# Attention of a vision layer on one core: four batches in turn with selection matmuls, or one stream of slots with the heads passed through DRAM

## The chip, the cores and the metric

One core of a Trainium2 chip runs the whole program in one launch. The metric is the device time of one execution in microseconds (us). A slot, a piece and a head are units of this kernel and are explained below.

## The reference

The layer has three parts. A token mixer makes `h` from `x` (4 batches of 512 tokens, of which 256 features are used); a class token is put in front, so a batch has T = 513 rows. Differential attention with 16 heads follows, and then a routed feed-forward part. The change touches the first two.

```python
hidden = relu(x @ W0.T) * (x @ W1.T);  h = concat(cls, hidden @ Wo.T)
xn = layernorm(h)
q1, q2, k1, k2 = (xn @ W).reshape(B, T, 16, 16)      # for Wq1, Wq2, Wk1, Wk2
v = (xn @ Wv).reshape(B, T, 16, 32)
a1, a2 = softmax(causal(q1 @ k1.T / 4)), softmax(causal(q2 @ k2.T / 4))
y = (a1 - lam * a2) @ v
y = layernorm_per_head(y) * (1 - LAMBDA_INIT)
o = y.reshape(B, T, 512) @ Wc;  x2 = h + o           # then 64 experts, 8 per token, and a shared one
```

## The kernel before, in words

The first part of the program (lines 28 to 1063) makes `h` and `o` and stores them in DRAM; the second part (from line 1202) is the feed-forward part, and it is not touched.

**Slots.** The attention of one batch is 64 slots: head n = slot // 4, query block i = slot % 4 of 128 rows, with 128 (i + 1) keys. A slot goes through these steps, each on one engine. `scores` (TensorE, line 980) makes both score tiles in PSUM and adds the causal mask. VectorE takes the row maximum (line 765). ScalarE takes both exponentials (line 521). Four slots later VectorE combines the two into `pr` (line 776). Five slots later TensorE transposes it (`turn`, line 1001), VectorE or ScalarE copies it out of PSUM in the slot after that (lines 760 and 507), and seven slots later TensorE multiplies by the values (`values`, line 1012). Slots with c even go through VectorE's copy, odd ones through ScalarE's. `take_y` (line 694) reads a finished head. The score tiles have two places in PSUM, so `scores` of slot s waits for the exponentials of slot s - 2.

**Pieces.** Everything else is cut into pieces, each with a PSUM bank that the next user must wait for: `x`, `gu`, `to` (token mixer), `xh` (normalised rows), `qk` (projection of a group of four heads), `qkt` (the same for the 513th row), `v`, `tt`, `tv`, `ty` (attention of the 513th row), `yt`, `pc` (output projection). They belong to this batch, the one before or the one after. `schedule` (line 223) spreads them over the half slots by costs written by hand. The order of every engine is written out from this table: each engine runs its own loop `batch` over the slots, and batches 1 and 2 are one loop body.

**Heads.** A matmul in full fp32 is replaced for the scores by a product of high and low halves: `qk` leaves the queries and keys of four heads as two tiles `qs` and `ks` (high and low, type F32R). A head needs its 32 rows of these repeated in the pattern of `q4` and `k4`, four times 16 rows for each of two maps. That is the piece `rp`: two matmuls of 128x512 with the constant selection matrix `sel` for the queries and two for the keys, per head, then two ScalarE copies (line 474) and one VectorE copy (line 643) out of PSUM. There are 64 heads in four batches, so 256 such matmuls (line 916).

**Between batches.** A batch has 64 slots with scores and 7 more (`last_slot`, line 194) in which only the end of the pipeline runs. The scores of the 513th rows of the next batch (`tail_scores`, line 956, 32 matmuls in banks 0 and 1) stand in these 7 slots, and the first scores of the next batch wait for their exponential.

**SP's queue.** SyncE issues all DMAs of this part: the weights, the 2 MB of `x` per batch, the stores of `h` and `o`, and after the first `h` the clearing of `x_pages` for the second part (`empty_row`, line 331, eight DMAs of 3264 KB). Before the attention of batch 0 a `prologue` runs the token pieces and all `qk` pieces of that batch.

Of the kernel before, what the change touches and what calls it, by code (L numbers as in the profile page):

```python
# [27 lines left out]
def vit_layer(nc, x, cls_tok, W0, W1, Wo, Wq1, Wq2, Wk1, Wk2, Wv, Wc, lq1, lk1, lq2, lk2,  # L28
              router_w, correction_bias, up_w, down_w, shared_up_w, shared_down_w, out):
    B, S, D, E = x.shape  # L30
    P = 128
# [38 lines left out]
    ys = nc.dram_tensor("y_rows", [YR, D], F32, kind="Internal").ap()  # L70

# [11 lines left out]
    with ExitStack() as ctx:  # L83
# [3 lines left out]
        def sem(name):  # L87
# [8 lines left out]
        sel = sb("sel", [P, 2, 2, HG, P], F32R)  # L96
# [10 lines left out]
        lam_in = sb("lam_in", [P, 4, H, HS])  # L107
# [25 lines left out]
        q4 = sb("q4", [P, 2, 2, S], F32R)  # L133
        k4 = sb("k4", [P, 2, S], F32R)
        v = sb("v", [P, NR, H * VD])
# [34 lines left out]
            qk_ps hi_sb lo_sb qkt_ps qkt_hi qkt_lo qblk_sb v_ps v_sb rp_ps rpq_sb rpk_sb  # L170
# [5 lines left out]
         qk_ps, hi_sb, lo_sb, qkt_ps, qkt_hi, qkt_lo, qblk_sb, v_ps, v_sb, rp_ps, rpq_sb, rpk_sb,  # L176
# [3 lines left out]
         ) = (sem(n) for n in names)  # L180


        TP = 4
        YB = 6
        BG = 7
# [11 lines left out]
        NORM_Y = 3  # L197
# [4 lines left out]
        w1_raw = flat[:, EC * D:2 * EC * D].rearrange("p (c d) -> p c d", c=EC)  # L202
        wo_raw = flat[:, 2 * EC * D:2 * EC * D + DC * DE].rearrange("p (c d) -> p c d", c=DC)
# [19 lines left out]
        def schedule(first, last):  # L223


            at = [[] for _ in range(2 * (last_slot + 1))]
# [3 lines left out]
            free = [2 * sl + half for sl in range(TAIL_SLOT) for half in range(2)  # L230
                    if (sl % NQ, half) in ((0, 0), (0, 1), (1, 0), (2, 1)) and (sl < SLOTS or half == 1)]

            todo = [("v", i, 0, 4, 0) for i in range(NQ)]

            todo += [(kind, i, -1, {"yt": 1, "pc": 4}[kind], 2 * NORM_Y) for kind, i in projection_pieces]
            todo += [("v", NQ, 0, 4, 0), ("tt", 0, 0, 2, 0), ("tv", 0, 0, 10, 0), ("ty", 0, 0, 2, 0)]
            todo += [(kind, i, 1, {"x": 1, "gu": 4, "to": 4, "xh": 1, "qkt": 15}[kind], 0)
                     for kind, i in token_pieces()]

            todo += [("qk", j, 1, 4, 2 * (NQ * (HG * (j // 2 + 1) - 1) - 1)) for j in range(2 * NG)]  # L240
            total = sum(job[3] for job in todo)
            done = 0
            stats_from = 0
            for kind, i, t, share, first_half in todo:
                if kind == "xh":

                    first_half = stats_from + 2 * NQ
                pace = PACE * 2 * TAIL_SLOT * done / total
                k = min(f for f in free if f >= max(first_half, pace))
                free = [f for f in free if f > k]  # L250
                done += share
                if kind == "to":
                    stats_from = k
                if not (first and t < 0) and not (last and t > 0):
                    at[k].append((kind, i, t))
            if not last:
                at[2 * SLOTS].append(("rp", 0, 1))
                at[2 * SLOTS + 2].append(("rp", 1, 1))
            return at

        prologue = ([(k, i, 0) for k, i in token_pieces()] + [("qk", j, 0) for j in range(2 * NG)]
                    + [("rp", 0, 0), ("rp", 1, 0)])

        plan = schedule(False, False)
        slot_of = {piece: k // 2 for k, at_k in enumerate(plan) for piece in at_k}
        last_piece = [piece for at_k in plan for piece in at_k][-1]


        centre_slot = [0] + [NQ * HG * k + L_PV for k in range(1, NG)]
        centre_slot[0] = min(c for c in range(slot_of[("ty", 0, 0)] + 1, SLOTS)  # L270
                             if all(abs(c - other) >= NQ for other in centre_slot[1:]))

        turn_of = [sum(c < centre_slot[k] for c in centre_slot) for k in range(NG)] + [NG]
        norm_rows = [slot_of[("xh", i, 1)] - 1 for i in range(NR)]

        def bank_of(k):


            return {(0, 1): 1, (1, 1): 3}.get((k // 2 % NQ, k % 2), BG) if k < 2 * SLOTS else BG

# [8 lines left out]
        def left(kind, i, t):  # L289
# [3 lines left out]
                    "rp": ((rpq_sb, rpk_sb)[i % 2], t * H + (i // 2 + 1)),  # L293
# [8 lines left out]
        def _(sp):  # L302
# [16 lines left out]
            def store(b, ready, src, dst, done):  # L319
                for i in range(NR):  # L320

                    sp.wait_ge(ready, b * NR + (i + 1))
                    sp.dma_start(dst[bass.ds(b * T + P * i, rn[i]), :], src[0:rn[i], i, :]).then_inc(done, 16)


            sp.wait_ge(x_ps, DC)
            load_x(sp, 1)
# [23 lines left out]
        def _(pool):  # L351
# [42 lines left out]
            def batch(b, first, last):  # L394

                if not first:
                    head_scale(b - 1, NG)
# [672 lines left out]

    NTI = PAGES
# [774 lines left out]
```

## Time and profile before

| | us |
|---|---|
| median of 3 runs (lowest to highest) | 1528.19 (1526.72 to 1531.44) |
| the profiled execution: its time | 1542.45 |
| the profiled execution: span from first to last instruction | 1540.5 |
| mean granted TensorE clock of that execution | 0.853 |
| busy in the span: PE, DVE, ACT, POOL | 1209.7, 921.9, 760.2, 422.8 |

The profiled execution is 14.3 us longer than the median run. Its span lacks 1.95 us of its time, which lie around the program. A busy time is the time in which at least one instruction of the engine ran; TensorE's matmuls overlap, so a group's busy time is more than what it costs in a row of others.

### The profile page before, as it was taken

To read this page: it belongs to the slowest core of one execution; us is meant where nothing else is said; L and a number is where in the kernel's file an instruction comes from. 1 tells how busy PE (TensorE), PEld (TensorE's weight loads), DVE (VectorE), ACT (ScalarE), POOL (GpSimd) and SP (SyncE) were. 2 spreads that over 40 slices of the span, in tenths; PEclk is the share of its full clock that TensorE was granted. 3 is DMA by queue.
4 is the path that set the end of the run, shared out by engine and by line. 5 is a ranking of instruction groups with operands and counts; after the bars stand their busy time and mean duration, and the time that the engine had idled before them with its cause. 6 is when DMAs were issued, how large, how long until landed. Compare 5 with 4: busy or idle time off the path is not lost. (4 is left out here: it accounts for less than half of the span.)

```text
span 1540.5 us, 23811 instructions
## 1 busy us (share of the span) xinstructions
PE 1209.7 (79%) x6408; PEld 923.9 (60%) x6408; DVE 921.9 (60%) x2560; ACT 760.2 (49%) x2127; POOL 422.8 (27%) x436
## 2 busy tenths in 40 slices
PE   6889989899999899988898994754153499978771
PEld 5556776666776677776666773533132387766661
DVE  4347775665767566767559772888801144456667
ACT  2156554465545474546456651243131377766671
POOL 0000110101111101111102111177775276655551
PEclk9889978898969898969899766587676799999996
DMA  9893000002000000000000003822224755666555
GB/s 219 272 351 128 22 8 1 1 1 69 11 5 1 2 15 1 15 1 1 1 14 1 1 1 104 267 98 109 106 109 137 235 166 177 181 219 188 188 164 195
DMA packets 121336, 145.78 MB, mean 95 GB/s; under 512 B 28922, under 2 KB 108417, under 8 KB 119182
## 3 DMA queue, kind: packets, MB, share of 16 engines
q1 hardware_dynamic: 103306, 107.74, 23.1%
q0 software_dynamic: 15616, 34.72, 6.2%
q10 hardware_dynamic: 2312, 2.10, 0.4%
q8 instruction: 45, 0.74, 0.2%
q14 instruction: 57, 0.47, 0.1%
HBM read 76.78 MB, written 76.07 MB: 99 GB/s over the span
## 5 line engine op out<-in xcount | busy, mean ns | idle before, releaser
L521 ACT ACTIVATE pr<-ps,negm 128x128 f32<-128x128 f32 (+3 forms) x512 | 265.7, 525 | 197.2 <-DVE negm L765 195.8
L765 DVE TENSOR_REDUCE negm<-ps 128x2 f32<-128x256 f32 (+3 forms) x256 | 209.5, 820 | 103.9 <-PE ps L998 103.6
L1317 POOL DMA_INDIRECT y_rows<-x2t x192 | 190.2, 991 | 142.1 <-ACT x2t L1391 74.1
L390 POOL TENSOR_TENSOR ysq<-y 128x512 f32<-128x512 f32 (+1 forms) x20 | 20.8, 1038 | 757.6 <-DVE y L715 757.6
L1023 PEld LDWEIGHTS ps<-v,att_t 128*128 128x128 f32 x1280 | 198.5, 220 | 47.1 <-issue 34.6
L1023 PE MATMUL ps<-v,att_t 128*128 128x32 f32 x1280 | 198.2, 290 | 19.2 <-DVE yraw L697 15.3
L996 PE MATMUL ps<-k,q 128*128 128x128 f32 (+3 forms) x512 | 194.8, 440 | 12.8 <-ACT q L474 4.9
L1310 POOL DMA_INDIRECT x_pages<-wres,slot x136 | 131.5, 967 | 66.2 <-issue 36.5
L1382 ACT COPY hsh<-wres 128x512 f32 x192 | 118.8, 619 | 62.6 <-issue 60.0
L1008 PE MATMUL ps<-ident,pr 128*128 128x128 f32 x640 | 133.5, 311 | 17.1 <-DVE pr L776 17.1
L1798 PE MATMUL ps<-hsh,hid 128*128 128x256 f32 x384 | 129.9, 421 | 16.4 <-DVE hid L1644 12.6
L776 DVE SCALAR_TENSOR_TENSOR pr<-pr,coef 128x128 f32<-128x128 f32 (+3 forms) x256 | 139.3, 545 | 2.3
L1785 PE MATMUL ps<-ident,x2t 128*128 128x128 f32 x384 | 81.9, 297 | 69.7 <-DMA x2t<-x_pages 69.5
L996 PEld LDWEIGHTS ps<-k,q 128*128 128x128 f32 x512 | 112.1, 221 | 38.2 <-issue 20.2
L1639 DVE COPY x2t<-ps 128x256 f32<-128x256 f32 x192 | 80.8, 421 | 81.9 <-PE ps L1785 78.6
L1785 PEld LDWEIGHTS ps<-ident,x2t 128*128 128x128 f32 x384 | 72.3, 199 | 94.5 <-issue 55.0
L998 PE MATMUL ps<-causal,identb 128*128 128x128 bf16 x512 | 123.8, 247 | 0.0
L1792 PE MATMUL ps<-x2t,hsh 128*128 128x128 f32 x768 | 123.0, 285 | 0.1
L1644 DVE TENSOR_TENSOR hid<-x2t 128x128 f32<-128x128 f32 x192 | 56.2, 293 | 106.5 <-ACT x2t L1387 98.5
L1008 PEld LDWEIGHTS ps<-ident,pr 128*128 128x128 f32 x640 | 96.5, 185 | 21.6 <-DVE pr L776 21.1
L1792 PEld LDWEIGHTS ps<-x2t,hsh 128*128 128x128 f32 x768 | 107.8, 203 | 0.6 <-DVE x2t L1639 0.5
L521 ACT ACTIVATION_READ_ACCUMULATOR pr<-ps,negm 128x1 f32 x512 | 101.5, 198 | 0.0
(267 smaller groups left out, 2069.6 us busy)
## 6 DMA issues: line engine op xcount, KB each, us to landing
x_pages<-empty_row SPq DMA_DIRECT2D x8, 3264.0 KB, 25.4
x2t<-x_pages SPq DMA_DIRECT2D x192, 128.5 KB
xraw<-in_x_dram SPq DMA_DIRECT2D x4, 2048.0 KB, 9.2
wres<-in_L_ffn_up_w_dram SPq DMA_DIRECT2D x8, 1024.0 KB, 11.9
wres<-in_L_ffn_down_w_dram SPq DMA_DIRECT2D x8, 1024.0 KB, 12.2
wsh<-y_rows SPq DMA_DIRECT2D x6, 1024.0 KB, 5.3
work<-y_rows SPq DMA_DIRECT2D x6, 1024.0 KB
wres<-y_rows SPq DMA_DIRECT2D x4, 1024.0 KB, 9.0
```

What stands on the lines that cost most here:

```text
L521: e = nc.scalar.activation(pr[:, n % 2, m, po[i]:po[i] + nk], score_view(i)[:, m, :], ACT.Exp, bias=negm[:, n % 2, i, m:m + 1], accum_out= ...
L765: nc.vector.tensor_reduce(negm[:, n % 2, i, :], score_view(i), AX_X, ALU.max, negate=True).then_inc(max_sb, 1)
L776: nc.vector.scalar_tensor_tensor(out=pr[:, n % 2, 0, cut], in0=pr[:, n % 2, 1, cut], scalar=coef[:, n % 2, i:i + 1], in1=pr[:, n % 2, 0, cut],
L996: nc.tensor.matmul(dst[:, m, :], q4[:, n % 2, m, P * i:P * (i + 1)], k4[:, n % 2, 0:nk], start=True, stop=False)
L998: last = nc.tensor.matmul(dst[:, m, P * i:nk], identb[:, :], causal[:, :], start=False, stop=True)
L1008: last = nc.tensor.transpose(ps[:, TP + c % 2, P * j:P * (j + 1)], pr[:, n % 2, 0, po[i] + P * j:po[i] + P * (j + 1)], ident[:, :])
L1023: last = nc.tensor.matmul(ps[:, YB, VD * i:VD * (i + 1)], att_t[:, po[i] + P * j:po[i] + P * (j + 1)], v[:, j, VD * n:VD * (n + 1)], start ...
L1310: nc.gpsimd.indirect_dma_start(xs[:, :], bass.IndirectOffsetOnAxis(slot[0:m, t, j:j + 1].bitcast(U32), 0), xc[0:m, k, j, :], None).then_in ...
L1317: nc.gpsimd.indirect_dma_start(ys[:, :], bass.IndirectOffsetOnAxis(xg[:, u, IDW:IDW + 1].bitcast(U32), 0), y[:, i % WB, :], None, bounds_c ...
L1785: last = nc.tensor.transpose(ps[:, u % 2, P * c:P * (c + 1)], xg[:, u, c:D:DC], ident[:, :])
L1792: last = nc.tensor.matmul(ps[:, 2 + u % 2, 0:P], wst[:, u % WB, I * c:I * (c + 1)], xgt[:, u % 2, c, :], start=(c == 0), stop=(c == DC - 1))
L1798: nc.tensor.matmul(ps[:, 4 + u % 2, 0:D], hid[:, u % 2, :], wst[:, u % WB, DC * I:WC], start=True, stop=True).then_inc(down_ps, 1)
```

## The change

Heads are no longer copied out by `sel` and the `rp` pieces. After each `qk` piece SyncE stores the high and low tiles of a group to `head_dram` in the repeated layout (`split_store`: four DMAs of 256 KB, 1 MB for each `qk` piece, 8 pieces per batch), and loads each head from there (`head_load`: two DMAs for `q4` and one for `k4`, 512 KB per head) into one of three buffers. A load waits until all splits issued so far have landed, and until the scores of the head three before it are done. A head is loaded two heads ahead.

The four batches become one stream of 256 slots, written out in full, with one end of 10 slots instead of four of 7. `tail_scores` stands in slot 11 of its own batch and uses banks 6 and 7. Each slot holds at most one piece, placed at even distances by its number in a list instead of by costs; 47 pieces are in 64 slots. The `v` pieces move into the batch before (for batch 0 into the prologue), with two buffers for `v`. In a slot TensorE now runs scores, values, turn, piece. The distances change from 4, 5, 7 to 5, 7, 10 slots, and both copies of a turned tile stand at the start of the slot in which TensorE turns it. `sel` and its setup on VectorE (one memset, 32 copies) go.

```diff
-        L_ATT, L_TURN, L_PV = NQ, NQ + 1, NQ + 3
-        last_slot = SLOTS - 1 + L_PV
-        TAIL_SLOT = SLOTS + NQ - 1
-        PACE = 0.9
+        L_ATT, L_TURN, L_PV = NQ + 1, NQ + 3, NQ + 6
+        TAIL_SLOT = 11
+        PROJECT = L_PV + 4
+        END = B * SLOTS + L_PV + NQ
...
-            for n in range(1, H):
-                at[2 * (NQ * n - 3) + 1].append(("rp", 2 * n, 0))
-                at[2 * (NQ * n - 2)].append(("rp", 2 * n + 1, 0))
...
+            free = [sl for sl in range(SLOTS) if abs(sl - TAIL_SLOT) > 1]
+            todo = early + middle + tail + late
+            at, last_to = {}, 0
+            for j, (kind, i, dt) in enumerate(todo):
+                earliest = j * (SLOTS - 2) / len(todo)
...
+                sl = min(f for f in free if f >= earliest)
+                free = [f for f in free if f > sl]
+                at[sl] = (kind, i, dt)
...
+            def split_store(b, j):
+                g, qk = divmod(j, 2)
+                sp.wait_ge(lo_sb, b * (2 * NG) + (j + 1))
...
+                for c in range(4):
+                    part = c // 2 if qk == 0 else c % 2
+                    sp.dma_start(head_dram[b % 2, qk, g, :, :, c, :, :].rearrange("j m d n -> (j m) d n"),
+                                 (qs, ks)[qk][:, part, g, 0:S].bitcast(F32)).then_inc(split_out, 16)
+
+            def head_load(n):
+                b, g, j = n // H, n % H // HG, n % HG
+                sp.wait_ge(split_out, 64 * splits)
+                wait(sp, s_ps, NQ * (n - QB + 1))
+                for m in range(2):
+                    sp.dma_start(q4[4 * HS * m:4 * HS * (m + 1), n % QB, m, :].bitcast(F32),
+                                 head_dram[b % 2, 0, g, j, m].rearrange("c d n -> (c d) n")
+                                 ).then_inc(head_in[n % QB], 16)
+                sp.dma_start(k4[:, n % QB, :].bitcast(F32),
+                             head_dram[b % 2, 1, g, j].rearrange("m c d n -> (m c d) n")).then_inc(head_in[n % QB], 16)
...
             sp.wait_ge(empty_sb, 2)
             for k in range(0, PAGES, PAGES // 8):
                 sp.dma_start(xs[P * k:P * (k + PAGES // 8), :].rearrange("(k p) n -> p k n", p=P),
                              empty_row[:, :].unsqueeze(1).to_broadcast([P, PAGES // 8, XW])).then_inc(pages_out, 16)
...
+            for j in range(2 * NG):
+                split_store(0, j)
+                splits += 1
+                if j == 1:
+                    for n in range(QB):
+                        head_load(n)
+            for sl in range(B * SLOTS):
+                n = sl // NQ + QB - 1
+                if sl % NQ == 0 and QB <= n < B * H:
+                    head_load(n)
...
+            for sl in range(END):
+                if sl < B * SLOTS:
+                    scores(sl)
+                if 0 <= sl - L_PV < B * SLOTS:
+                    values(sl - L_PV)
+                if 0 <= sl - L_TURN < B * SLOTS:
+                    turn(sl - L_TURN)
+                if sl % SLOTS == TAIL_SLOT and sl < B * SLOTS:
+                    tail_scores(sl // SLOTS, sl)
+                if sl in piece_at:
...
+                    run(*piece_at[sl], PIECE_BANK[sl % NQ])
```

How the instructions move, first on SP's queue before the attention of batch 0, where L331 and L339 are the clearing of `x_pages`. Before:

```order
L323 DMA h_scratch<-h 1x256
L331 DMA x_pages<-empty_row 128x24x272 x8
L299 DMA xraw<-in_x_dram 128x4x1024
L323 DMA h_scratch<-h 128x256 x4
L323 DMA h_scratch<-h 1x256
```

After, where L319 is the split store, and L327 and L330 are the loads of one head:

```order
L307 DMA h_scratch<-h 1x256
L339 DMA x_pages<-empty_row 128x24x272 x8
L319 DMA head_scratch<-qs 8x16x512 x4
L319 DMA head_scratch<-ks 8x16x512 x4
L327 DMA q<-head_scratch 64x512 x2
L330 DMA k<-head_scratch 128x512
```

The first head's data now stand behind the eight DMAs of the clearing, on the same queue.

On TensorE at the end of a batch, before (L1023 is `values`, L1008 `turn`, L916 `rp`, L964 `tail_scores`, L996 `scores`):

```order
L916 MATMUL ps<-qs,sel 128x512 x2
L1023 MATMUL ps<-v,att_t 128x32 x2
L1008 MATMUL ps<-ident,pr 128x128 x4
L916 MATMUL ps<-ks,sel 128x512 x2
L1023 MATMUL ps<-v,att_t 128x32 x3
L1008 MATMUL ps<-ident,pr 128x128
L1023 MATMUL ps<-v,att_t 128x32 x4
L1008 MATMUL ps<-ident,pr 128x128 x2
L964 MATMUL ps<-ks,qblk 128x512 x16
L964 MATMUL ps<-ks,qblk 128x2 x16
```

After, from the last slot of a batch into the first of the next (L931 and L933 are `scores`, L961 `values`, L946 `turn`, L802 the piece `x`):

```order
L931 MATMUL ps<-k,q 128x512
L933 MATMUL ps<-causal,identb 128x128
L961 MATMUL ps<-v,att_t 128x32 x2
L946 MATMUL ps<-ident,pr 128x128
L931 MATMUL ps<-k,q 128x128
L933 MATMUL ps<-causal,identb 128x128
L931 MATMUL ps<-k,q 128x128
L933 MATMUL ps<-causal,identb 128x128
L961 MATMUL ps<-v,att_t 128x32 x3
L946 MATMUL ps<-ident,pr 128x128 x2
L802 MATMUL ps<-ident,xraw 128x128 x4
```

The slots without scores between batches are gone, and so are the `rp` matmuls; the piece stands behind values and turn.

## Rows read from the trace of the kernel before

**Rows 1.** Busy time by stage: us, each engine with its count, PEclk, DMA share, GB/s

```profile
86.00:282.00 196.00, 177.40 (x970) 130.88 (x971) 135.40 (x304) 110.82 (x343) 17.18 (x10) 0.90 0.26 84
282.00:300.70 18.70, 16.60 (x98) 14.96 (x99) 8.79 (x21) 6.08 (x16) 0.00 (x0) 0.83 0.00 1
300.70:504.00 203.30, 188.22 (x1028) 139.17 (x1027) 138.13 (x309) 113.01 (x349) 21.19 (x12) 0.90 0.05 17
913.00:948.00 35.00, 26.28 (x118) 22.04 (x118) 9.47 (x23) 7.26 (x17) 3.94 (x2) 0.62 0.05 16
...
86.00:948.00 862.00, 779.69 (x4274) 587.58 (x4274) 570.39 (x1263) 466.56 (x1429) 83.11 (x46) 0.87 0.08 26
```

**Rows 2.** The same view for three single heads (four slots each)

```profile
203.70:214.10 10.40, 6.70 (x49) 5.45 (x47) 10.18 (x33) 6.29 (x20) 5.03 (x4) 0.91 0.00 0
...
333.00:344.60 11.60, 11.53 (x76) 8.79 (x74) 7.19 (x16) 7.79 (x25) 0.00 (x0) 1.00 0.01 1
488.20:497.40 9.20, 7.95 (x53) 5.83 (x51) 9.06 (x24) 5.87 (x19) 3.65 (x2) 1.00 0.00 1
```

**Rows 3.** Who waited for whom from 86 to 948: us in total, times, longest

```profile
ACT pr L521 <- DVE negm L765: 195.8, 159, 5.8
DVE negm L765 <- PE ps L998: 103.6, 96, 2.8
```

**Rows 4.** Groups of instructions from 86 to 948: count, busy us, mean ns, idle before

```profile
L916 PE MATMUL ps<-qs,sel 128*128 128x512 f32 x126 | 52.1, 500 | 0.0
L916 PE MATMUL ps<-ks,sel 128*128 128x512 f32 x126 | 51.0, 490 | 3.7 <-ACT q L474 3.7
L905 PE MATMUL ps<-wv,xt 128*128 128x512 f32 (+1 forms) x80 | 44.4, 692 | 4.5 <-DVE k L643 4.5
L643 DVE CAST k<-ps 128x512 fp32r<-128x512 f32 x63 | 43.1, 684 | 3.2 <-PE ps L916 3.2
```

**Rows 5.** TensorE in order of time at 268 us: start, us, what

```profile
268.10 0.72 PE L916 MATMUL ps<-qs,sel 128*128 128x512 f32 x2
268.65 0.34 PE L996 MATMUL ps<-k,q 128*128 128x384 f32 x1
...
269.18 0.72 PE L916 MATMUL ps<-ks,sel 128*128 128x512 f32 x2
269.73 0.97 PE L1023 MATMUL ps<-v,att_t 128*128 128x32 f32 x8
```

**Rows 6.** Landmarks in order of time: first `x` piece, clearing, tail scores, maxima, last copy

```profile
17.52 1.96 PE L851 MATMUL ps<-ident,xraw 128*128 128x128 f32 x8 [0.76 <-DMA xraw<-in_x_dram]
...
47.97 62.96 SPq L331 DMA_DIRECT2D x_pages<-empty_row  x8
...
79.61 5.65 PE L964 MATMUL ps<-ks,qblk 128*128 128x512 f32 x32 [1.56 <-DVE k L643]
...
89.18 0.40 DVE L765 TENSOR_REDUCE negm<-ps 128x2 f32<-128x256 f32 x1
...
117.54 0.41 DVE L765 TENSOR_REDUCE negm<-ps 128x2 f32<-128x256 f32 x1
...
912.85 1.23 DVE L765 TENSOR_REDUCE negm<-ps 128x2 f32<-128x1024 f32 x1 [1.42 <-PE ps L998]
...
947.74 0.36 ACT L484 COPY o<-ps 1x256 f32<-1x256 f32 x1 [1.45 <-PE ps L952]
```

**Rows 7.** Stages of 2 us at the end of the clearing, columns as in rows 1

```profile
122.00:124.00 2.00, 1.77 (x16) 1.36 (x15) 2.00 (x5) 1.10 (x5) 0.00 (x0) 1.00 1.13 350
124.00:126.00 2.00, 1.74 (x11) 0.95 (x11) 1.91 (x6) 1.93 (x7) 0.00 (x0) 1.00 0.56 172
```

**Rows 8.** DMA issues before 250 us: count, KB each, median us from issue to landing

```profile
x_pages<-empty_row SPq DMA_DIRECT2D x8, 3264.0 KB, 25.4
xraw<-in_x_dram SPq DMA_DIRECT2D x3, 2048.0 KB, 9.7
...
wv<-in_L_attn_Wv_dram SPq DMA_DIRECT2D x1, 512.0 KB, 5.0
```

More of the change, by code:

```diff
@@ L530, in _ @@
             for k, (kind, i, t) in enumerate(prologue):
                 piece(kind, i, t, k % 4)
[L532 to L536 removed]
+            for sl in range(END):
+                c = sl - L_TURN
+                if 0 <= c < B * SLOTS and c % 2 == 1:
+                    i = c % NQ
+                    act.wait_ge(att_ps, c + 1)
+                    wait(act, pv_ps, c - NQ + 1)
+                    nc.scalar.copy(att_t[:, po[i]:po[i + 1]], ps[:, TP[1], 0:P * (i + 1)]).then_inc(attt_odd, 1)
+                if sl in piece_at:
+                    piece(*piece_at[sl], PIECE_BANK[sl % NQ])
+                if sl % SLOTS == TAIL_SLOT and sl < B * SLOTS:
+                    tail_exp(sl // SLOTS)
+                if sl < B * SLOTS:
+                    n, i = divmod(sl, NQ)
+                    nk = P * (i + 1)
+                    act.wait_ge(max_sb, sl + 1)
+                    wait(act, att_ps, sl - 2 * NQ + 1)
+                    for m in range(2):
+                        e = nc.scalar.activation(pr[:, n % 2, m, po[i]:po[i] + nk], score_view(i)[:, m, :],
+                                                 ACT.Exp, bias=negm[:, n % 2, i, m:m + 1],
+                                                 accum_out=lsum[:, n % 2, m, i:i + 1])
+                    e.then_inc(exp_sb, 1)
@@ L907, in piece @@
                     last.then_inc(v_ps, 1)
-                elif kind == "rp":
-                    n, qk = divmod(i, 2)
-                    g, j = divmod(n, HG)
-                    src = (qs, ks)[qk]
-                    pe.wait_ge(lo_sb, t * (2 * NG) + (2 * g + qk + 1))
-                    for part in range(2):
-                        last = nc.tensor.matmul(dst, sel[:, qk, part, j, :], src[:, part, g, 0:S],
-                                                start=(part == 0), stop=(part == 1))
-                    last.then_inc(rp_ps, 1)
                 elif kind == "tt":
@@ L1019, in values, with run @@
                 if i == 0:
-                    wait(pe, y_sb, b * H + n)
+                    wait(pe, y_sb, c // NQ)
                 for j in range(i + 1):
                     last = nc.tensor.matmul(ps[:, YB, VD * i:VD * (i + 1)], att_t[:, po[i] + P * j:po[i] + P * (j + 1)],
-                                            v[:, j, VD * n:VD * (n + 1)], start=(j == 0), stop=(j == i))
+                                            v[:, b % 2, j, VD * n:VD * (n + 1)], start=(j == 0), stop=(j == i))
                 last.then_inc(pv_ps, 1)
-            def run(kind, i, b, dt, bank):
-                bank_free(b, bank)
-                before[bank] = (kind, i, dt)
-                piece(kind, i, b + dt, bank)
-            def batch(b, first, last):
-                at = schedule(first, last)
-                for s in range(last_slot + 1):
-                    if s < SLOTS:
-                        scores(b, s)
-                    if s == TAIL_SLOT and not last:
-                        tail_scores(b + 1)
-                    for kind, i, dt in at[2 * s]:
-                        run(kind, i, b, dt, bank_of(2 * s))
-                    if s >= L_PV:
-                        values(b, s - L_PV)
-                    if s >= L_TURN and s - L_TURN < SLOTS:
-                        turn(b, s - L_TURN)
-                    for kind, i, dt in at[2 * s + 1]:
-                        run(kind, i, b, dt, bank_of(2 * s + 1))
+            def run(kind, i, t, bank):
+                bank_free(bank)
+                before[bank] = (kind, i, t)
+                piece(kind, i, t, bank)
             for k, (kind, i, t) in enumerate(prologue):
```

440 lines of the change are left out of this document (176 added, 264 removed).

## The prediction

> **What bounds the kernel now.** I read the stages first [rows 1]. From the first scores at 86 us to the last copy of the attention at 948 us [rows 6] TensorE is busy for 779.7 of 862 us, VectorE for 570.4. The second part of the program starts right behind and is not touched, so the question is when this stage ends. It ends earlier only by what TensorE's row of work loses, or by what its 82 us of idle time lose.
>
> Then single heads [rows 2], which show two states. In the head at 333 us, with a piece in every slot, TensorE is busy for 11.53 of 11.60 us and VectorE for 7.19. In the heads at 203.7 and 488.2 us VectorE is busy for 10.18 of 10.40 and 9.06 of 9.20 us, and TensorE only for 6.70 and 7.95. So each head takes as long as the fuller engine, and the fuller one changes. The waits say the same [rows 3]: ScalarE waits for VectorE's maxima, VectorE for TensorE's scores; nothing waits long for ScalarE. The time between two batches (from 282 to 300.7 us, seven slots without scores) is no idle time of TensorE: it is busy for 16.6 of 18.7 us [rows 1], with the ends of the pipeline and the tail scores. Joining the batches therefore does not give back 3 x 19 us; it lets that work lie beside VectorE's.
>
> **The change, part by part.**
>
> *The `rp` pieces go.* 252 of the 256 matmuls are in the groups, at 490 to 500 ns each [rows 4], but they overlap their neighbours. In a row of others a pair holds TensorE for 0.55 us, from 268.10 to 268.65 and from 269.18 to 269.73 [rows 5]. 128 pairs make 70.4 us at full clock, and 70.4 / 0.87 = 81 us at the mean clock of the stage [rows 1]. VectorE loses the copies of `k`, 43.1 us [rows 4]; ScalarE loses its copies of `q`, which cover nobody.
>
> *TensorE's work in the stream.* 779.7 less 81, less 26.3 for the end from 913 us on, which stays [rows 1], less 11.1 for the `v` pieces of batch 0 (a quarter of 44.4 [rows 4]), which move ahead of the stream, plus 5.65 for the tail scores of batch 0 [rows 6], which move into it: 667 us.
>
> *How dense it gets.* VectorE has 570.4 - 43.1 = 527 us. Before, the share of TensorE was 0.905 over the stage (779.7 / 862), between 0.99 in heads full of pieces and 0.86 or less in heads without any [rows 2]. Now at most one piece stands in a slot, at even distances, so the two states are mixed within each head. Against this, on odd slots VectorE's copy waits for the `turn` of the same slot, where it had the one of the slot before. TensorE then runs scores, values and turn ahead of the maximum. I take 0.94, between the two rows and nearer to the fuller head because 47 of 64 slots hold a piece: 667 / 0.94 = 710 us, 2.77 per slot. VectorE would be busy for 74% of it. Bounds: 0.86 (776 us) and 0.99 (674 us).
>
> *Setup.* The memset and the copies of `sel` are costed at nothing: TensorE's first `x` piece waits for the DMA of `x` [rows 6]. If that cover were gone they would be worth about 2 us. Five `v` pieces in the prologue cost nothing either: they end long before the data of head 0 land.
>
> *The queue that the heads pass.* This is what can eat the gain. The first splits stand behind the clearing of `x_pages` on SP's queue. SP is held by its eight issues from 47.97 to 110.93 us [rows 6], and the DMA share falls from 1.13 to half of that in the stage from 124 to 126 us [rows 7], so the last clearing ends at about 125.0. Before, nothing of the attention needed that queue, and the first maximum came at 89.18 us [rows 6].
>
> The price p of 1 MB of splits has no row. From below: the clearing itself, 8 x 3264 KB = 25.5 MB from 47.97 to 125.0 us, 3.0 us per MB. From above: `wv`, 512 KB in rows of 2 KB as here, lands in 5.0 us [rows 8], so 10 us per MB if nothing overlaps. I take 5.5, the geometric mean, since the four DMAs of a split overlap each other but are small. The destination of a split is written in 8 blocks of 16 rows, where the clearing has 128 rows outermost; no row shows what that does.
>
> By the Trainium skill, page DMA: Bandwidth & Descriptors, section Why a DMA increments its semaphore by 16 and not by 1, the slowest dimension of both sides sets how many of the 16 DMA engines a transfer uses, so 8 blocks would use 8. The row of the clearing alone would make p 3.0 and the whole sum 63 us of gain; the rule would make it twice that, 6.0, and the gain 13 us. No trace of the kernel before shows such a transfer.
>
> *Start.* 125.0, plus 2 x 5.5 for the two splits of group 0, plus 5.0 for 512 KB of head 0 (as `wv` [rows 8]), plus 1 for the first scores: first maximum at 142 us, 53 us later than now. TensorE idles meanwhile.
>
> *Head 3.* Its load waits for all eight splits. 136.0 plus 4.5 for heads 0 to 2 (1.5 MB at 3.0), plus 6 x 5.5, plus 5.0: it is in at 178.5. Slot 12 would be reached 28.4 us after the start (89.18 to 117.54 [rows 6]), at 170.4: a stall of 8 us.
>
> *Batch boundaries.* The eight `qk` pieces stand in slots 45 to 55, and the loads of heads 14, 15 and 16 in slots 48, 52 and 56, each behind a wait for all splits so far. From slot 45 on, with 2 us for each such wait: splits 0 and 1 until 14, 2 to 4 from 16 to 32.5, 5 to 7 from 36 to 52.5, head 16 in at 54.5 + 5.0 = 59.5. Slot 64 is due at 19 x 2.77 = 52.6: a stall of 7 us, three times, 21 in all. Nobody else waits for SP: the stores of `h` and `o` and the next `x` have whole batches.
>
> *Sum.* Last maximum at 142 + 710 + 8 + 21 = 881 us, where it is 912.85 now. Behind it 35.3 us to the end of the last copy [rows 6], plus 3 for three more slots of values and turns: 919 instead of 948.1, **29 us less**. Of the profiled execution, 1542.45, that leaves 1513; the median of the runs is 14.3 us below it, and I apply the same difference: 1528.19 - 29 = **1499 us**. The parts are -81 for `rp`, -5 for what moves out of and into the stream, -28 for less idle time in it, +53 at the start, +29 for stalls and +3 for the longer end.
>
> **The rivals.**
>
> *Splits as fast as the clearing.* Then p is 3.0: the start is 5 us earlier and both kinds of stall are gone, a gain of 29 + 34 = 63 us, 1465 us. For it: the same queue has just moved 350 GB/s [rows 7]. Against it: small transfers, another shape.
>
> *The splits' queue takes over (slower).* Each us on p costs 2 us at the start, 6 at head 3 and 8 at each of three boundaries, 32 in all, since TensorE waits for `head_in` in the first scores of a batch. The gain is gone from p = 29 / 32 + 5.5 = 6.4. At p = 8, in the upper half of my bounds, it is 29 - 80 = -51: 1579 us. For it: `wv`'s row and the one queue for all. Against it: several splits are in flight at once.
>
> *The slot's chain, not the work, sets the time (slower).* If the copy and the maximum behind the turn of the same slot keep TensorE at 0.86, as in the head at 488.2 us, the stream takes 776 us: 66 more, 37 slower than now, 1565 us. It would decide from a share of 0.90 down (741 us). For it: the heads bound by VectorE, and that the mean granted clock was 0.91 in one of them, the one with most idle time of TensorE, and 1.00 in the full head [rows 2]. Against it: with a piece in most slots TensorE has work while the maximum and the exponentials run.
>
> **How the numbers follow.** Within 0.3%, 4.6 us, this kernel's measurement cannot tell a change from none. My forecast has 0.50, with a range of its own from 1475 to 1520 (p from 4.8 to 6.0); of it 0.44 is faster and 0.04 the same. Fast splits have 0.20, all faster. The queue has 0.15, all slower. The chain has 0.15, of which 0.02 is the same. Faster 0.64, same 0.06, slower 0.30. The range goes from 1455 to 1560: it holds the forecast, fast splits, and the milder half of each of the slower cases, and leaves out 2 in 10.
>
> **What would show it.** Step by step: the first maximum at 142 us; a gap of about 8 us before slot 12 and of 7 us before slots 64, 128 and 192, each ended by a DMA of `q` or `k`; issues of splits that land 5 to 6 us apart; TensorE's share between these gaps near 0.94; the last copy at 919. The forecast is wrong if the split stores take under 4 or over 6.4 us per MB, or if TensorE's share in the stream stays under 0.90. It is wrong at the start if the first head lands before the clearing has ended.

## The result, and the profile after

The changed kernel is **slower**: 1607.06 us median of 4 runs (1601.4 to 1612.69) against 1529.82 us for the kernel before beside it, ratio 1.050 with a 95% interval of 1.044 to 1.056. I had forecast 1499 us, faster, with a range to 1560: the direction and the range both miss. The profiled execution took 1601.89 us, with a span of 1600.2 us and a mean granted clock of 0.791 (0.853 before). A granted clock of 1.00 is 2.4 GHz and one of 0.50 is 1.2 GHz; the figure of a stretch is a mean.

The last copy of the attention ends at 1007 us instead of 948 [rows 6]. These 59 us are the whole difference of the two profiled executions (1601.89 - 1542.45); the part behind it did not change. So the question is why this stage ends 59 us later, where I had forecast 29 us earlier: **88 us to find** between the two profiles. By medians the miss is 108 us (1607 for 1499), because the profiled execution of the kernel before lies 13 us above its median and that of the changed kernel 5 us below; most of the other 20 us comes from that, and it is not taken apart here.

Start with SP's queue in the changed kernel (start, duration, instruction; SP is held until its issues are taken):

```profile
110.64 11.47 SPq L319 DMA_DIRECT2D head_scratch<-qs  x4
122.15 4.14 SPq L319 DMA_DIRECT2D head_scratch<-ks  x4
135.94 1.16 SPq L327 DMA_DIRECT2D q<-head_scratch  x2
...
150.45 5.13 SPq L319 DMA_DIRECT2D head_scratch<-qs  x4
155.62 5.12 SPq L319 DMA_DIRECT2D head_scratch<-ks  x4
160.78 5.14 SPq L319 DMA_DIRECT2D head_scratch<-qs  x4
165.97 5.08 SPq L319 DMA_DIRECT2D head_scratch<-ks  x4
171.10 1.22 SPq L285 DMA_DIRECT2D xraw<-in_x_dram  x1
176.34 1.13 SPq L327 DMA_DIRECT2D q<-head_scratch  x2
```

Once the queue is full, an issue of 1 MB takes 5.1 us: the price p, forecast at 5.5. The first maximum is at 141.2 us (forecast 142). The loads of head 3 are issued at 176.3 us (forecast 173.5), and the data arrive 8.8 us later, where I had 5.0: the next 2 MB of `x`, issued just ahead of them, are in flight at the same time. I had overlooked them. The same queue by stage, the clearing first and then the splits:

```profile
118.00:122.00 4.00, 0.00 (x0) 0.00 (x0) 0.00 (x0) 0.00 (x0) 0.00 (x0) 0.50 1.13 352
126.00:130.00 4.00, 0.00 (x0) 0.00 (x0) 0.00 (x0) 0.00 (x0) 0.00 (x0) 0.50 0.53 205
```

The splits move 205 GB/s at a DMA share of 0.53, the clearing 352 GB/s at 1.13. That is the rule of the Trainium skill, page DMA: Bandwidth & Descriptors, section Why a DMA increments its semaphore by 16 and not by 1, by which 8 blocks outermost use 8 of the 16 engines; the trace agrees with it, with a DMA share of about half.

The waits of TensorE for the heads (in all, how often, the longest), then the one before slot 12 and the two at the first batch boundary (before slots 60 and 64):

```profile
PE ps L931 <- DMA k<-head_scratch: 106.5, 8, 54.7
```

```profile
185.17 0.45 PE L931 MATMUL ps<-k,q 128*128 128x128 f32 x1 [15.30 <-DMA k<-head_scratch]
...
337.59 0.30 PE L931 MATMUL ps<-k,q 128*128 128x128 f32 x1 [2.56 <-DMA k<-head_scratch]
...
359.63 0.45 PE L931 MATMUL ps<-k,q 128*128 128x128 f32 x1 [10.67 <-DMA k<-head_scratch]
```

54.7 us of the 106.5 are the start. The other seven waits are 51.8 us, where I had 29: 15.3 before slot 12 (forecast 8) and 36.5 at the three boundaries (forecast 21; 13.2 at the first). **23 of the 88 us** are found.

The rest shows by batch. The kernel before, cut at the first maximum of each batch (columns as in [rows 1]):

```profile
89.00:300.00 211.00, 191.15 (x1060) 143.61 (x1059) 142.62 (x319) 115.41 (x354) 17.18 (x10) 0.90 0.23 73
300.00:525.00 225.00, 205.64 (x1130) 154.91 (x1130) 147.17 (x329) 119.12 (x364) 21.19 (x12) 0.89 0.05 15
525.00:749.00 224.00, 205.86 (x1124) 154.17 (x1123) 146.70 (x328) 119.09 (x364) 21.12 (x12) 0.89 0.02 6
749.00:913.00 164.00, 148.60 (x844) 111.33 (x843) 123.10 (x262) 104.19 (x326) 19.68 (x10) 0.86 0.01 4
```

The changed kernel, cut in the same way:

```profile
141.00:361.00 220.00, 180.69 (x931) 133.98 (x930) 129.70 (x291) 95.50 (x318) 17.11 (x10) 0.79 0.36 119
361.00:569.00 208.00, 188.16 (x1059) 142.54 (x1060) 136.86 (x312) 100.92 (x332) 21.03 (x12) 0.87 0.30 96
569.00:777.00 208.00, 189.30 (x1062) 143.95 (x1062) 137.35 (x312) 100.75 (x332) 21.03 (x12) 0.86 0.27 86
777.00:971.00 194.00, 175.61 (x855) 138.19 (x854) 120.07 (x264) 87.72 (x298) 19.67 (x10) 0.65 0.14 42
```

Read the last row of each. In the last batch no `rp` pair is left (some 22 us of TensorE before), and yet it takes 194 us, where it took 164: TensorE is busy for 175.6 us instead of 148.6, with **nearly the same count** of matmuls (855 and 844), at a granted clock of 0.65 instead of 0.86. If the clock is always at one of its two levels, 0.65 means 1.2 GHz for some 70% of the batch. The two rows do not hold quite the same work: 60 records of `rp` and 20 of `v` are gone, and 32 of the tail scores and 59 of values and turns of the batch before have come in, which used to stand between the batches. So compare matmuls that stand in both, here the scores of a batch's widest slots (count, busy us, mean ns), before and after:

```profile
L996 PE MATMUL ps<-k,q 128*128 128x512 f32 x32 | 15.7, 549 | 0.7 <-ACT q L474 0.7
L931 PE MATMUL ps<-k,q 128*128 128x512 f32 x32 | 19.9, 678 | 1.7 <-ACT pr L523 1.6
```

These 32 records take 678 ns each instead of 549. Over the four batches TensorE is busy for 733.8 us where I had worked out 667. Without its stalls the stream takes 829.5 - 51.8 = 777.7 us from first to last maximum, where I had 710: **68 of the 88 us**. (Start and end are 3 us shorter than forecast, which closes the sum: 23 + 68 - 3.)

So there are two suspects: the queue, and the clock. Is the low clock a consequence of the stalls, or does it come from the thinner stream?

### The profile page after: what moved, and what is told of

Same layout as the page of the kernel before. It is cut to its first block and busy times, and to the rows that moved or that the text cites. A ratio compares the mean times of both kernels' runs of the same rounds, so it can differ in the third digit from the quotient of the medians.

```text
span 1600.2 us, 22495 instructions
## 1 busy us (share of the span) xinstructions
PE 1190.6 (74%) x6152; PEld 916.0 (57%) x6152; DVE 879.9 (55%) x2463; ACT 687.6 (43%) x1999; POOL 421.6 (26%) x436
## 5 line engine op out<-in xcount | busy, mean ns | idle before, releaser
L931 PE MATMUL ps<-k,q 128*128 128x128 f32 (+3 forms) x512 | 227.7, 502 | 142.0 <-DMA k<-head_scratch 106.5
L931 PEld LDWEIGHTS ps<-k,q 128*128 128x128 f32 x512 | 123.8, 243 | 191.2 <-issue 125.9
L961 PE MATMUL ps<-v,att_t 128*128 128x32 f32 x1280 | 227.1, 316 | 0.2
L961 PEld LDWEIGHTS ps<-v,att_t 128*128 128x128 f32 x1280 | 217.9, 246 | 0.8 <-issue 0.8
L946 PE MATMUL ps<-ident,pr 128*128 128x128 f32 x640 | 149.6, 342 | 1.8 <-ACT pt L493 1.8
L1232 POOL DMA_INDIRECT x_pages<-wres,slot x136 | 131.5, 967 | 66.2 <-issue 36.5
L933 PE MATMUL ps<-causal,identb 128*128 128x128 bf16 x512 | 132.8, 263 | 0.0
L946 PEld LDWEIGHTS ps<-ident,pr 128*128 128x128 f32 x640 | 114.5, 215 | 2.1 <-DVE pr L757 2.1
```

The costliest lines, as they stand in the source:

```text
L931: nc.tensor.matmul(dst[:, m, :], q4[:, n % QB, m, P * i:P * (i + 1)], k4[:, n % QB, 0:nk], start=True, stop=False)
L933: last = nc.tensor.matmul(dst[:, m, P * i:nk], identb[:, :], causal[:, :], start=False, stop=True)
L946: last = nc.tensor.transpose(ps[:, TP[c % 2], P * j:P * (j + 1)], pr[:, n % 2, 0, po[i] + P * j:po[i] + P * (j + 1)], ident[:, :])
L961: last = nc.tensor.matmul(ps[:, YB, VD * i:VD * (i + 1)], att_t[:, po[i] + P * j:po[i] + P * (j + 1)], v[:, b % 2, j, VD * n:VD * (n + 1)] ...
L1232: nc.gpsimd.indirect_dma_start(xs[:, :], bass.IndirectOffsetOnAxis(slot[0:m, t, j:j + 1].bitcast(U32), 0), xc[0:m, k, j, :], None).then_in ...
```

## The experiments

Theory S: the splits are slow by their shape, and the stalls are theirs. Theory C: the clock falls because the stream holds less for TensorE to do, stalls or not. The rival to C: the clock falls behind the stalls only, and comes back when they go. Ratios are to the kernel before in the same set of runs, with 95% intervals; its median was 1532 us in the first set and 1543 us in the other two, so ratios are compared between sets, not times.

### The stalls: shape and place of the splits

The scratch tensor is turned so that 128 rows stand outermost in the store; the loads read the same rows in another order, in both `q` and `k`:

```diff
-    head_dram = nc.dram_tensor("head_scratch", [2, 2, NG, HG, 2, 4, HS, S], F32, kind="Internal").ap()
+    head_dram = nc.dram_tensor("head_scratch", [2, 2, NG, HG, 2, HS, 4, S], F32, kind="Internal").ap()
-   head_dram[b % 2, qk, g, :, :, c, :, :].rearrange("j m d n -> (j m) d n")
+   head_dram[b % 2, qk, g, :, :, :, c, :].rearrange("j m d n -> (j m d) n")
```

> The change with one edit: the scratch layout has the four copies of a row side by side, so a split store has 128 rows outermost and not 8 blocks of 16 (the rows of a head are then in another order in both q4 and k4). Theory S (the shape of the split store halves its rate, and the 52 us of waits for heads after the start come from that): the DMA share in the splits goes from 0.53 to about 1.1, 1 MB takes 3 us instead of 5.14, the first maximum comes at 136 instead of 141, the wait before slot 12 falls from 15 to under 5 us and those of 2.6 and 10.7 us at each batch boundary to nothing; some 50 us less than the change, about 1552 us in a profiled run, 1.02 of before. Rival R (writes of this size to DRAM go at 204 GB/s whatever their shape): all waits stay, 1602 us.

Measured: 1540.18 us, ratio 1.004 (1.001 to 1.007), 67 us less than the changed kernel by medians. Its queue:

```profile
142.21 2.90 SPq L319 DMA_DIRECT2D head_scratch<-qs  x4
145.15 2.72 SPq L319 DMA_DIRECT2D head_scratch<-ks  x4
147.91 2.71 SPq L319 DMA_DIRECT2D head_scratch<-qs  x4
```

An issue of 1 MB takes 2.7 to 2.9 us instead of 5.1, the DMA share while they run is 1.05 instead of 0.53 (from 142 to 146 us), and TensorE's waits for heads fall from 106.5 us in eight to

```profile
PE ps L931 <- DMA k<-head_scratch: 52.6, 2, 50.3
```

which is the start and little else. Theory S is shown. But the last batch keeps its clock:

```profile
715.00:909.00 194.00, 178.12 (x845) 139.71 (x846) 120.53 (x265) 88.80 (x302) 19.67 (x10) 0.63 0.14 40
```

The second run leaves the shape alone and moves the clearing of `x_pages` off the start, cut into 32 DMAs that SP issues in every other slot from 12 to 42 of batches 0 and 1:

```diff
-            for k in range(0, PAGES, PAGES // 8):
...
+                if sl in clear_at:
+                    clear(clear_at.index(sl))
```

> The change with the clearing of x_pages cut into 32 DMAs that stand in slots 12, 14, ... 42 of batches 0 and 1 instead of ahead of the first split. Theory Q (the start is late only because of the queue): the first maximum comes at about 87 us instead of 141, 54 us less; the wait before slot 12 stays under 10 us. About 1545 us. Rival (the clearing costs the same wherever it stands, since head loads then wait behind it): the start is early but waits for heads grow by tens of us inside batches 0 and 1.

Measured: 1553.75 us, ratio 1.014 (1.008 to 1.019). The first maximum is at 87.1 us and the waits for heads are 50.6 us in seven. Starting 54 us earlier took 53 us off the time by medians: the start costs what it lasts, and the later stalls stay. The third run has both edits:

> Both edits. If the two causes are apart, the gains add: 106 us of waits of TensorE for heads fall to under 5, and the time is about 1602 - 104 = 1498 us, 0.97 of before. Theory C (part of the loss is the clock: TensorE was busy for 735 us in the stream where 667 were expected, at a granted clock of 0.79 against 0.87, because the waits let it fall): then the clock of the stage rises to 0.87 and 30 to 60 us more go, about 1450. Rival C2 (the clock is low because the stream has less matmul work, waits or no waits): it stays near 0.80 and the time near 1498.

Measured: 1489.8 us, ratio 0.970 (0.964 to 0.975). TensorE no longer waits for a head. My forecast for the profiled execution, less its stalls (29) and its late start (53), would be 1513 - 82 = 1431; this one's took 1491.55. So 60 us are still missing, and by batch they read:

```profile
88.00:279.00 191.00, 179.61 (x936) 133.17 (x934) 128.77 (x289) 94.22 (x315) 17.11 (x10) 0.82 0.58 190
279.00:471.00 192.00, 183.87 (x1062) 139.83 (x1062) 137.11 (x313) 100.35 (x333) 21.04 (x12) 0.89 0.53 174
471.00:664.00 193.00, 184.31 (x1061) 139.55 (x1059) 137.04 (x313) 100.38 (x332) 21.04 (x12) 0.89 0.28 93
664.00:856.00 192.00, 173.52 (x845) 135.80 (x843) 120.50 (x266) 89.06 (x302) 19.67 (x10) 0.65 0.14 41
sum 768.00, PE 721.31 PEld 548.35 DVE 523.41 ACT 384.00 POOL 78.86; mean PE 180.33 PEld 137.09 DVE 130.85 ACT 96.00 POOL 19.71
```

Three things are to be seen. TensorE's share is 721.3 / 768 = 0.94, the density that I had forecast. Batches 1 and 2 hold 184 us of TensorE work, which is the 206 of before less a quarter of `rp`'s 84: the forecast work, at the clock of before (0.89). What is over lies in batches 0 and 3, at clocks of 0.82 and 0.65. By an estimate from the rows of before, with what moved in and out of each batch counted line by line, they should hold some 160 and 130 us of TensorE's time; they hold 179.6 and 173.5. No stall is left and the clock is 0.65 all the same: the rival to C falls.

### The clock: work that nobody reads

If C holds, TensorE work put into the stream raises the clock, and may pay for itself. In each slot without a piece (98 in all, none of them from slot 10 to 14 of a batch) this run adds one fp32 matmul whose result nobody reads:

```diff
                     run(*piece_at[sl], PIECE_BANK[sl % NQ])
+                elif sl < B * SLOTS and sl % SLOTS not in (TAIL_SLOT - 1, TAIL_SLOT, TAIL_SLOT + 1, TAIL_SLOT + 2, TAIL_SLOT + 3):
+                    bank = PIECE_BANK[sl % NQ]
+                    bank_free(bank)
+                    nc.tensor.matmul(ps[:, bank, :], wv[:, 0, 0:P], wv[:, 0, :], start=True, stop=True)
```

> The third with one added matmul of 128x512 in fp32 (about 0.8 us at full clock, read by nobody) in each of 98 slots without a piece, 78 us of added TensorE work. If the granted clock of the stream depends on how much TensorE does at full rate (C2), the clock rises and the time grows by far less than 78 us, or falls. If the clock has other causes, the stream is 50 to 78 us longer than in the third.

Measured: 1451.45 us, ratio 0.946 (0.941 to 0.951): **more work on the bounding engine, and 38 us less time**. The matmuls hold TensorE for 59.8 us in all (from the start of each to the start of the next one, 196 records, two for each matmul), not for the 78 that I had taken. The same four windows:

```profile
87.00:271.00 184.00, 178.52 (x984) 125.28 (x983) 129.11 (x289) 93.68 (x315) 17.11 (x10) 0.93 0.60 198
271.00:465.00 194.00, 189.41 (x1087) 139.35 (x1086) 137.09 (x313) 100.05 (x332) 21.04 (x12) 0.92 0.53 172
465.00:659.00 194.00, 188.80 (x1095) 138.92 (x1094) 137.82 (x314) 100.80 (x333) 21.04 (x12) 0.93 0.29 93
659.00:823.00 164.00, 158.40 (x934) 108.71 (x933) 120.18 (x265) 88.23 (x302) 19.67 (x10) 0.95 0.16 48
```

The last batch has 89 more records and takes 164 us instead of 192, at a clock of 0.95. Batches 1 and 2, already at 0.89, gain nothing. Closer, the first two heads of the last batch, without these matmuls and then with them:

```profile
664.50:686.20 21.70, 19.90 (x92) 16.35 (x92) 12.69 (x28) 10.42 (x37) 0.00 (x0) 0.56 0.19 56
```

```profile
659.10:677.30 18.20, 18.08 (x111) 11.99 (x110) 12.71 (x28) 10.34 (x37) 0.00 (x0) 1.00 0.20 57
```

TensorE's busy share was 0.92 there already (19.90 of 21.70 us). In these rows a high busy share says nothing on the clock: at 1.2 GHz the same work fills the row.

By the Trainium skill, page TensorE: Matmul & The Clock Gate, Part 1: The HAM clock gate, the chip sets the clock by how busy TensorE has lately been; that these heads went from 0.56 to 1.00 when nothing but TensorE work was added agrees with it.

Is it local? The same with the matmuls in the slots of the last batch alone (condition `3 * SLOTS <= sl < B * SLOTS`):

> The version without stalls (1490 us), with the unread matmuls only in the slots of the last batch, which has fewest pieces. Theory that the clock follows TensorE's own work where it stands: the last batch takes about 164 us from its first to its last head as with the matmuls everywhere (191 without), with its clock at 0.95 and not 0.65, and the three batches before are unchanged at 574 us: about 1490 - 27 = 1463 us. Rival (the matmuls of the early batches set a state that lasts): the last batch keeps a clock near 0.65 and gets slower by its added 35 us at least, above 1510.

Measured: 1457.3 us, ratio 0.947 (0.940 to 0.954), nearly all of the gain with less than half of the matmuls (92 of 196 records). The last batch:

```profile
660.00:827.00 167.00, 159.92 (x930) 110.86 (x930) 120.03 (x264) 87.61 (x301) 19.67 (x10) 0.94 0.15 46
```

The three before it take 190, 192 and 192 us at 0.82, 0.90 and 0.90, as without any. The effect stands where the work stands.

How much must it be? 128 columns instead of 512, in the same 98 slots:

```diff
-                    nc.tensor.matmul(ps[:, bank, :], wv[:, 0, 0:P], wv[:, 0, :], start=True, stop=True)
+                    nc.tensor.matmul(ps[:, bank, 0:P], wv[:, 0, 0:P], wv[:, 0, 0:P], start=True, stop=True)
```

> The version without stalls (1490 us, ratio 0.970), with unread matmuls in the same 98 slots of 128 columns instead of 512: a quarter of the work, some 20 us at full clock, the same count of instructions. Theory (what counts is how much TensorE is occupied): a quarter to a half of the 38 us, 10 to 19 us faster than 1490, clock between 0.82 and 0.85. Rival (any instruction that breaks the idle time does it): the whole 38 us and more, since it costs less, below 1452. Second rival (a step: below a certain amount nothing is gained): within 5 us of 1490.

Measured: 1464.41 us, ratio 0.952 (0.947 to 0.958), some 27 us less than without by the ratios: between my theory and its first rival. In the last batch it is a matter of amount:

```profile
652.00:834.00 182.00, 162.33 (x935) 133.79 (x936) 119.78 (x264) 87.96 (x301) 19.67 (x10) 0.77 0.14 43
```

182 us at 0.77, between 192 at 0.65 and 164 at 0.95. The other three take 565 us from the first maximum of batch 0 to that of batch 3, where it was 577 without and 572 with the wide ones. There the thin ones do no worse; the 7 us between thin and wide are from one execution of each, and this version's six runs lie up to 20 us apart.

Does it hold with the stalls in place? The changed kernel as it is, plus the same 98 matmuls:

> The changed kernel as it is, with its splits of 8 blocks, plus the unread fp32 matmul of 128x512 on wv in every slot that holds no piece (98 slots, about 78 us of TensorE work at full clock) and nothing else. Theory (two causes that add, the stalls of the split queue and the lower clock of the thinner stream): the matmuls gain here what they gained without stalls, 38 us, so 1607 - 38 = 1569, with a granted clock of about 0.84 in the stream where it was 0.79, and the waits for k of about 107 us stay, or grow a little since the stream comes earlier to its heads. Rival (the clock falls mostly because of the stalls, and the matmuls cannot hold it over them): gain under 15 us, clock about 0.80. Second rival (work is work): 30 to 80 us slower.

Measured: 1573.78 us, ratio 1.021 (1.014 to 1.029), where the changed kernel has 1.050: some 44 us less by the ratios, 33 by medians of the two sets, for 38 expected. The waits stay, as forecast:

```profile
PE ps L931 <- DMA k<-head_scratch: 108.1, 8, 54.5
```

and the last batch takes 169 us at 0.93. The two causes add.

Not every stretch at 1.2 GHz is one with little in it. The head of slots 44 to 47 holds the piece `qkt`, which runs 32 matmuls of one column each in a row, and then the first `qk` pieces. With `turn` ahead of `values` and all 98 unread matmuls in place (the last but one version below) it reads:

```profile
205.00:207.00 2.00, 2.00 (x21) 1.97 (x21) 1.87 (x5) 0.35 (x2) 1.66 (x1) 1.00 0.37 102
207.00:209.00 2.00, 2.00 (x14) 2.00 (x13) 1.30 (x3) 1.52 (x5) 1.24 (x1) 0.62 0.52 164
209.00:211.00 2.00, 2.00 (x11) 2.00 (x11) 0.00 (x0) 0.00 (x0) 0.00 (x0) 0.50 0.03 8
```

The one-column matmuls run from 206.5 to 212.6 us. The clock falls from 1.00 to 0.50 while TensorE has no idle time at all, and stays there until 221 us, through a `qk` piece of 128x512. That these matmuls bring the clock down was not tried by itself.

### What removing `rp` is worth in the kernel before

This is half of my first term, -81 us, tried by itself: the kernel before with one matmul of each `rp` pair; the low halves of queries and keys are left out of `q4` and `k4`, so the scores are coarser:

```diff
-                    for part in range(2):
+                    for part in range(1):
                         last = nc.tensor.matmul(dst, sel[:, qk, part, j, :], src[:, part, g, 0:S],
-                                                start=(part == 0), stop=(part == 1))
+                                                start=True, stop=True)
```

> The kernel before, with one matmul of 128x512 per rp piece in place of two: the low halves of queries and keys are left out of q4 and k4. All copies, waits and pieces stay. It removes 128 matmuls of 0.275 us (half of a pair's 0.55 us), 35 us of TensorE work at full clock, from the same stage in which my prediction removed the pairs. By the rule of my prediction (work that goes is worth its duration over the mean clock): 35 / 0.87 = 40 us faster, 1490. Theory (work that goes from a stream whose clock follows its work gives part back in a lower clock): at most half, 0 to 20 us faster, with a granted clock in the stage of 0.80 to 0.85 instead of 0.87.

Measured: 1531.9 us, ratio 0.996 (0.992 to 1.0005). TensorE is held by `rp` for 48.6 us instead of 84.4, 36 less, and the time falls by 5.5 us by the ratio (-1 to 12; 11 by medians). By the rule of my prediction it would be 40. The last batch:

```profile
740.00:905.00 165.00, 153.28 (x810) 116.22 (x810) 123.10 (x261) 104.24 (x326) 19.68 (x10) 0.78 0.01 4
```

It has 34 matmuls less than before and takes the same 165 us, at 0.78 instead of 0.86. Only 8 of the 36 us come out in the profile (last maximum 905 instead of 913 us). The other direction, one unread matmul in each slot of the kernel before that holds no piece (39 us of TensorE's time by 168 records):

> The kernel before, with one unread fp32 matmul of 128x512 on wv (0.8 us at full clock) in each slot that holds no piece; everything else as it is. Its granted clock in the stage was 0.87, and its heads without pieces had 0.91 to 1.00, those with half clock the ones beside them. Theory (the clock follows TensorE's work in this kernel too, but the rp pairs already hold it up in most places): little to gain, within 10 us of the kernel before, clock in the stage at 0.90 or more. Rival (work is work, in a stage where TensorE is busy for 0.905 of the time): 20 to 60 us slower. Second rival (the same gain as in the stream): 25 to 40 us faster.

Measured: 1535.47 us, ratio 0.996 (0.993 to 0.998). 39 us of work cost nothing, and if anything give 6 us; the clock of its four batches is 0.94, 0.95, 0.95 and 0.99, the last one:

```profile
753.00:912.00 159.00, 150.58 (x898) 103.92 (x897) 121.75 (x261) 103.89 (x326) 19.68 (x10) 0.99 0.01 4
```

My theory had this right. So in this kernel 36 us of TensorE work taken out, or 39 put in, moved the time by some 6 us by the ratios, and at most 12 by the intervals. Half of the `rp` matmuls were nearly free: they kept the clock up.

### The order in a slot

The version without stalls, with `turn` ahead of `values` in each slot, the order that the change turned round:

> The version without stalls (128 rows outermost, clearing issued late; 1490 us), with turn before values in each slot, as the kernel before had it the other way round in the changed one; nothing else. Theory that values ahead of the turn help, because the turn waits for VectorE's combined tile and the values have their copy long before: turned round, each of 256 slots waits a little longer at the turn with nothing to cover it, some 0.1 us, 5 to 25 us slower. Rival, that VectorE's copy behind the same slot's turn is the tighter wait: the turn 0.2 us earlier lets the copy and the maximum come earlier, 5 to 25 us faster. Third: both have slack, within 5 us of 1490.

Measured: 1481.4 us, ratio 0.962 (0.955 to 0.970), against 0.970 (0.964 to 0.975) with `values` first. The intervals overlap. Once more, with the 98 unread matmuls in both:

> The version without stalls and with the unread matmuls in 98 slots (1451 us, ratio 0.946), with turn before values in each slot. Without the unread matmuls that order gave ratio 0.962 against 0.970, 8 us, with intervals that overlap. Theory (VectorE's copy stands behind the same slot's turn, so an earlier turn lets copy and maximum come earlier): 5 to 12 us faster again, 1439 to 1446, ratio about 0.941. Rival (the 8 us were the spread of two sets of runs): the same within 4 us, ratio 0.946.

Measured: 1450.45 us, ratio 0.943 (0.939 to 0.947), against 0.946 (0.941 to 0.951). In the profiled executions the stream is 9 and 3 us shorter with `turn` first. Both point the same way and neither settles it. By these intervals the order of values and turn is worth under 2%, which does not explain a loss of 5%.

Last, unread matmuls in slots 12 and 13 too, behind the tail scores (five more, since the others hold a piece), with `turn` first:

> As the run before it, with an unread matmul also in slots 12 and 13 of each batch, behind the tail scores, where the head took 13.4 us with a granted clock of 0.50 in the last batch. Theory that the clock follows TensorE's work there as elsewhere: head 3 of a batch goes from 13.4 to about 11.5 us, some 2 us in each batch that was at half clock, 2 to 8 us in all. Rival (that head waits for the exponential of the tail scores in ScalarE, and the clock falls behind that wait, whatever stands in the slots): no gain, 0 to 4 us slower for 8 more matmuls.

Measured: 1442.77 us, ratio 0.937 (0.933 to 0.940), beside 0.943 in the same set: 8 us by medians, the intervals just touch. It is the fastest version of this study, some 6% faster than the kernel before, but the place of the gain is not the one expected. The head of slots 12 to 15 takes 14.4, 17.4, 15.5 and 13.9 us in the four batches, where it took 17.1, 17.0, 17.1 and 13.5, and the head of slots 44 to 47, where nothing was added, is 3.6 and 3.8 us shorter in batches 0 and 1 (clock 0.78 and 0.79 instead of 0.65). So a part of these 8 us is not where the work was put, and its cause stays open.

## Why the prediction was wrong, point by point

**Right.** The start: first maximum at 141.2 us for 142, by the rate p = 5.1 for 5.5, so that neither fast splits nor a slower queue came true. The stalls lie where they were forecast, before slot 12 and before slots 64, 128 and 192, with a shorter one ahead of each of the last three (2.6 us before slot 60) that was not. The density of the stream between stalls: 0.94, in the changed kernel (733.8 of 777.7 us) as in the version without any. The length from the last maximum to the last copy: 36 us for 38.

**Stalls, mis-sized: 52 us for 29.** At head 3 it is 15.3 for 8: its loads are issued 2.8 us later than forecast and take 3.8 us longer to arrive, with the next `x` in flight beside them. I had costed that transfer at nothing ("the next `x` have whole batches": so it has, but who stands behind it has not). That `x` is what slows them was not tried by itself, but the same trace speaks for it: head 16, with two heads' loads behind it as here and no `x` in flight, arrives 4.5 us after its issue (355.15 to 359.63). At the boundary I let the splits begin with slot 45. Its scores start at 289.94 us, but its `qk` piece runs until 296.9 and the first split is issued at 298.24, 8.3 us later; the four slots 44 to 47 take 20 us, at a clock of 0.64. From the first split to the first scores of slot 64 it takes 61 us, where I had 59.5, and that is partly luck: each wait for splits in flight takes 5 to 6 us, where I had 2 (and let 3.5 pass once, from 32.5 to 36), and the issues of the eight splits take 35 us, where I had 44.

**The step that failed: TensorE's work in the stream, 667 us for 734.** I took each us of removed work as 1 / 0.87 us and carried the mean clock of before over to the stream. Both assume that the clock is a property of the stage. It moves with TensorE's work: the halved `rp` gave 5.5 us where the rule gave 40. The version without stalls has 721 us of TensorE's time, 54 over, in the first and the last batch. Of the other 13 us, 7 remain with fast splits behind a late start, where there are no stalls within the stream but 2 us (728.6 us); they are not taken apart. The sum did hold where the clock stayed as before, in batches 1 and 2. I had the rows in hand: [rows 2] show a granted clock of 0.91 in the head with most idle time and 1.00 in the full one, and I used them as a reason for a rival (the chain that keeps TensorE at 0.86), not for the sum. That rival named the wrong quantity too: the busy share was 0.94, the clock was what fell. What the runs leave open is how much of the lower clock comes from each part of the change (no `rp`, pieces spread out, batches joined); only half of `rp` was taken out alone.

**The rivals.** The queue was slower only by its stalls, +23 us, and could not have turned the forecast alone: 1499 + 23 = 1522, still under the 1528 of before. The stream at the lower clock could have: 1499 + 68 = 1567. In the version without stalls some 40 us of the extra TensorE time stand in the last batch alone, more than the whole forecast gain.

## What to carry to other kernels

A TensorE us in a stage whose granted clock is under 1 and moves from head to head has no fixed price. Before taking work out of it, read the clock by stage and head, and ask what keeps it up where it is high. Here it fell in the stretches that had least matmul work left and behind a row of one-column matmuls. In the first kind a matmul that nobody reads bought more than it cost; its best size is found by trying. A DMA to a scratch tensor is costed by its outermost dimension, and every transfer between it and its reader on the queue belongs to the reader's wait.

## What was not expected of the hardware

98 unread matmuls, 59.8 us of the bounding engine's time, made the kernel 38 us faster. TensorE kept a busy share of 0.92 through two heads at a mean clock of 0.56: a thin stream at 1.2 GHz looks as full as a dense one at 2.4 GHz, and in these rows being full did not bring the clock back.
